# Idle-time TensorE products ahead of seven stages, and a rebuilt expert mixture in a one-core tower kernel

### What is the reference?

```python
h = h + _L1_ffn_ref(_layernorm(h, axis=-1), router_w, w1, b1, w2, b2)   # 8192 nodes, 64 features, 8 experts

logits = tokens @ router_w.T
probs = softmax(logits)
rw, re = top_k(probs, 2)
rw = rw / max(rw.sum(-1), 1e-12)
combine = zeros((N, E)).at[arange(N), re].set(rw)
out = tokens
for e in range(NUM_EXPERTS):
    h = gelu(tokens @ w1[e] + b1[e])
    y = h @ w2[e] + b2[e]
    out = out + combine[:, e:e + 1] * y
```

### What was edited?

A new helper issues bf16 products of 512 columns on a spare PSUM bank from a zeroed tile; nothing reads what they leave. They are put ahead of waits in seven stages. In the mixture the first products and Gelus of eight groups are moved into the normalising and routing phase, one group after every second step. The second product takes the hidden values as the stationary operand, so that it comes out by node and goes straight to `h`; ScalarE's copy, the third product, and the reads of gate rows into `lines` are gone. The second biases are applied before the loop by eight products of turned gates with a block-diagonal operand, and VectorE adds each to `h`.

```diff
@@ -64,6 +64,12 @@
             c.used.clear()
 
 
+def stay_busy(nc, c, spare, n):
+
+    for _ in range(n):
+        nc.tensor.matmul(spare, c.ident_b[:, 0:spare.shape[0]], c.idle[:, :], start=True, stop=True)
+
+
 class Done:
 
 
@@ -91,6 +97,7 @@
             nc.gpsimd.memset(c.ident[:, :], 0.0)
             nc.gpsimd.memset(c.upper[:, :], 1.0)
             nc.gpsimd.memset(c.zeros[:, :], 0.0)
+            nc.gpsimd.memset(c.idle[:, :], 0.0)
             nc.gpsimd.memset(c.ones[:, :], 1.0)
             nc.gpsimd.iota(c.iota_i[:, :], [[1, P]], base=0, channel_multiplier=0)
             done.add(nc.gpsimd.iota(c.part_i[:, :], [[P, 2]], base=0, channel_multiplier=1))
@@ -413,6 +420,7 @@
 
             @block.tensor
             def _(pe):
+                stay_busy(nc, c, num_ps[0][:, :, :].rearrange("p b d -> p (b d)"), 40)
                 pe.wait_ge(cleared, 2)
                 pe.wait_ge(e_ready, 2)
                 for dh in range(2):
@@ -1177,6 +1185,7 @@
 
             @block.tensor
             def _(pe):
+                stay_busy(nc, c, node_ps[1][:, :], 20)
                 for s in range(BATCH):
                     for half in range(2):
                         pe.wait_ge(hot_ready, 2 * s + half + 1)
@@ -1325,6 +1334,7 @@
 
                 pe.sem_inc(copied, 2)
                 pe.sem_inc(read, 2)
+                stay_busy(nc, c, turn_ps[1][:, :, :].rearrange("d a p -> d (a p)"), 100)
                 if n:
                     pe.wait_ge(loaded, 16)
                 with pe.Fori(0, LOOPS) as i:
@@ -1431,6 +1441,7 @@
 
             @block.tensor
             def _(pe):
+                stay_busy(nc, c, turn_ps[0][:, :, :].rearrange("d a p -> d (a p)"), 44)
                 pe.wait_ge(normed, 1)
                 for n in range(N):
                     last = nc.tensor.transpose(turn_ps[n // 4][:, n % 4], x[:, n], c.ident[:, :])
@@ -1595,6 +1606,8 @@
                 with pe.Fori(TURN_AT // 2 + 1, COL_GROUPS // 2) as i:
                     for half in range(2):
                         look_up(half, 2 * i + half)
+                pe.wait_ge(taken, COL_GROUPS + 1)
+                stay_busy(nc, c, row_ps[0][:, 0:4].rearrange("p a n -> p (a n)"), 104)
 
             @block.gpsimd
             def _(pool):
@@ -1858,13 +1871,17 @@
 
             @block.tensor
             def _(pe):
+                spare = y_ps[3][:, :, :].rearrange("p a d -> p (a d)")
+                stay_busy(nc, c, spare, 22)
                 pe.wait_ge(part_ready, 1)
                 for k in range(3):
                     last = nc.tensor.transpose(part_ps[:, k], part[:, k], c.ident[:, :])
                 last.then_inc(turned, 1)
+                stay_busy(nc, c, spare, 16)
                 pe.wait_ge(lines_ready, 1)
                 nc.tensor.transpose(back_ps[:, 0], open_max[:, 1:P + 1], c.ident[0:ROW, 0:ROW])
                 nc.tensor.transpose(back_ps[:, 1], open_sum[:, :], c.ident[0:ROW, 0:ROW]).then_inc(turned_back, 1)
+                stay_busy(nc, c, spare, 8)
                 pe.wait_ge(back_ready, 1)
                 pe.sem_inc(hot_free, 2)
                 with pe.Fori(0, TILES // N8 // 2) as i:
@@ -2108,7 +2125,7 @@
 
     E, N = EXPERTS, TILES // T4
     PAIRS, WIDE = E // 2, T4 * P
-    EARLY, BROAD, LINES, EXP_AFTER = 8, 4, 4, 4
+    EARLY, BROAD = N // 2, 4
     RING_H = EARLY + 1
     with Stage(nc, c) as ctx:
         sb, ps, sem = ctx.sb, ctx.ps, ctx.sem
@@ -2118,39 +2135,41 @@
         logits, gates, rank = sb("logits", [P, TILES, E]), sb("gates", [P, TILES, E]), sb("rank", [P, TILES, E])
         top, sx = sb("top", [P, TILES]), sb("sx", [P, 2, TILES, E])
         router_w, w1_sb, b1_sb = sb("router_w", [P, E]), sb("w1_sb", [P, PAIRS, P]), sb("b1_sb", [P, PAIRS])
-        w2_sb, back_w = sb("w2_sb", [P, PAIRS, D]), sb("back_w", [P, D])
+        w2_sb, bias_w = sb("w2_sb", [P, PAIRS, D]), sb("bias_w", [P, P // E, D])
         hid = sb("hid", [P, RING_H, PAIRS, WIDE])
         broad = sb("broad", [P, BROAD, PAIRS, WIDE])
         centred, square = (broad[:, 2 * j:2 * j + 2].rearrange("p a b n -> p (a b n)").rearrange("p (t d) -> p t d", d=D) for j in range(2))
         gate_t = sb("gate_t", [TILES, E, P])
-        lines = sb("lines", [P, LINES, WIDE])
+        gate_b = sb("gate_b", [P, TILES * E // P, P])
         hid_ps = [ps(f"hid_ps{j}", [P, WIDE]) for j in range(PAIRS)]
-        sum_ps = [ps(f"sum_ps{j}", [D, T4, P]) for j in range(2)]
-        back_ps = [ps(f"back_ps{j}", [P, T4, D]) for j in range(2)]
+        turn_ps = [ps(f"turn_ps{j}", [P, T4, P]) for j in range(2)]
+        sum_ps = [ps(f"sum_ps{j}", [P, T4, P]) for j in range(2)]
+        bias_ps = [turn_ps[j][:, :, :].rearrange("p a (b d) -> p (a b) d", d=D) for j in range(2)]
         loaded, bias_in, cleared, step, staged, turned, added, copied, projected, read = (
             sem(n) for n in ("loaded", "bias_in", "cleared", "step", "staged", "turned", "added", "copied", "projected", "read"))
         ask, told, gates_ready, gates_turned, gates_laid, gates_sent = (
             sem(n) for n in ("ask", "told", "gates_ready", "gates_turned", "gates_laid", "gates_sent"))
-        hid_done, hid_read, gated, summed, sum_read, backed, finished, stored = (
-            sem(n) for n in ("hid_done", "hid_read", "gated", "summed", "sum_read", "backed", "finished", "stored"))
+        hid_done, hid_read, gated, summed, finished, stored, parts_turned, parts_laid, biased, bias_added, x_cleared = (
+            sem(n) for n in ("hid_done", "hid_read", "gated", "summed", "finished", "stored", "parts_turned", "parts_laid", "biased", "bias_added", "x_cleared"))
         broad_in = [sem(f"broad_in{j}") for j in range(BROAD)]
-        line_in = [sem(f"line_in{j}") for j in range(LINES)]
         norm = Norm(nc, ctx, "norm", TILES, D)
 
         with nc.Block() as block:
 
             @block.gpsimd
             def _(pool):
-                nc.gpsimd.memset(x_t[D:P, :, :], 0.0).then_inc(cleared, 1)
-                nc.gpsimd.memset(lines[D:P, :, :], 0.0).then_inc(cleared, 1)
+                nc.gpsimd.memset(x_t[D:P, :, :], 0.0).then_inc(x_cleared, 1)
+                pool.wait_ge(x_cleared, 1)
+                nc.gpsimd.memset(bias_w[:, :, :], 0.0).then_inc(cleared, 1)
 
             @block.sync
             def _(sp):
                 load_all(sp, [(router_w[0:D, :], w["router_t"]), (w1_sb[0:D, :, :], w["moe_w1"]), (b1_sb[:, :], w["moe_b1"])], loaded)
                 for j in range(2):
                     sp.dma_start(w2_sb[j * D:(j + 1) * D, :, :], w["moe_w2"][j * D:(j + 1) * D, :, j * D:(j + 1) * D]).then_inc(loaded, 16)
-                sp.wait_ge(cleared, 4)
-                sp.dma_start(back_w[D:D + E, :], w["moe_b2"]).then_inc(bias_in, 16)
+                sp.wait_ge(cleared, 2)
+                for t in range(P // E):
+                    sp.dma_start(bias_w[t * E:(t + 1) * E, t], w["moe_b2"]).then_inc(bias_in, 16)
                 sp.wait_ge(gates_laid, 2)
                 sp.dma_start(gate_rows.rearrange("e (t p) -> t e p", p=P), gate_t[:, :, :]).then_inc(gates_sent, 16)
                 sp.wait_ge(gates_sent, 16)
@@ -2162,9 +2181,6 @@
                         sp.dma_start(broad[j * D:(j + 1) * D, g % BROAD],
                                      gate_rows.rearrange("(o a j) n -> j o a n", o=1, j=2)[j, :, :, cols].to_broadcast([D, PAIRS, WIDE])
                                      ).then_inc(broad_in[g % BROAD], 16)
-                    if g >= LINES:
-                        sp.wait_ge(backed, g - LINES + 1)
-                    sp.dma_start(lines[D:D + E, g % LINES], gate_rows[:, cols]).then_inc(line_in[g % LINES], 16)
 
             @block.tensor
             def _(pe):
@@ -2173,7 +2189,7 @@
                     if u >= 2:
                         pe.wait_ge(copied, u - 1)
                     for k in range(T4):
-                        last = nc.tensor.transpose(sum_ps[u % 2][:, k], stage[:, u % 2, k], c.ident[:, :])
+                        last = nc.tensor.transpose(turn_ps[u % 2][0:D, k], stage[:, u % 2, k], c.ident[:, :])
                     last.then_inc(turned, 1)
 
                 def project(u):
@@ -2181,7 +2197,7 @@
                     if u >= 2:
                         pe.wait_ge(read, u - 1)
                     for k in range(T4):
-                        last = nc.tensor.matmul(back_ps[u % 2][:, k, 0:E], x_t[:, u * T4 + k], router_w[:, :], start=True, stop=True)
+                        last = nc.tensor.matmul(sum_ps[u % 2][:, k, 0:E], x_t[:, u * T4 + k], router_w[:, :], start=True, stop=True)
                     last.then_inc(projected, 1)
 
                 def up(g, j):
@@ -2191,47 +2207,48 @@
 
                 def down(g):
                     if g >= 2:
-                        pe.wait_ge(sum_read, g - 1)
-                    for j in range(PAIRS):
-                        if j % 2 == 0:
-                            pe.wait_ge(gated, 2 * g + j // 2 + 1)
```

(91 more changed lines are left out.)

### Where does the old version spend its time?

The page is one execution under the profiler, slowest core; times in us unless marked ns, Lnnn a source line. Parts: engine busy times, 40 slices in busy tenths (PEclk is TensorE's granted clock), DMA queues, the critical chain, the costliest instruction groups (busy, mean ns, idle before and its releaser), DMA issues. The chain is left out here.

```text
span 2736.6 us, 61577 instructions
## 1 busy us (share of the span) xinstructions
PE 2202.6 (80%) x25379; PEld 1721.5 (63%) x25379; DVE 2108.4 (77%) x4446; ACT 1385.5 (51%) x2070; POOL 279.3 (10%) x306
## 2 busy tenths in 40 slices
PE   2688889457878785797999999999938848995879
PEld 1455568456667633497999999999927634332634
DVE  2899989988888547558999999999961874666424
ACT  0333459456767101365678777778713425334332
POOL 0000000000000550170000000000027310111000
PEclk9999999778989697898999999999957878997589
DMA  2799980000000000223223232333230000000056
GB/s 85 231 288 294 284 248 6 0 1 1 1 0 9 28 19 1 70 79 131 85 108 123 107 130 107 124 108 137 94 116 9 1 1 1 0 0 4 1 121 163
DMA packets 101940, 226.87 MB, mean 83 GB/s; under 512 B 23926, under 2 KB 56566, under 8 KB 98936
## 3 DMA queue, kind: packets, MB, share of 16 engines
q1 hardware_dynamic: 91064, 195.08, 22.9%
q10 hardware_dynamic: 4608, 27.27, 2.5%
q0 software_dynamic: 6144, 3.03, 0.6%
HBM read 186.88 MB, written 38.40 MB: 82 GB/s over the span
## 5 line engine op out<-in xcount | busy, mean ns | idle before, releaser
L1576 PE MATMUL s_row_ps<-s_table,s_hot 128*128 128x96 bf16 x18432 | 793.4, 207 | 43.5 <-DVE s_hot L1662 22.9
L1576 PEld LDWEIGHTS s_row_ps<-s_table,s_hot 128*128 128x128 bf16 x18432 | 791.6, 98 | 45.2 <-issue 27.6
L272 PE MATMUL s_dist_ps<-s_gap,s_pick 128*128 128x256 f32 x2048 | 497.9, 395 | 20.4 <-ACT s_gap L288 20.4
L288 ACT ACTIVATE s_gap<-s_query,s_negkey 128x256 f32<-128x256 f32 x1024 | 428.9, 503 | 142.2 <-PE s_dist_ps L272 131.4
L272 PEld LDWEIGHTS s_dist_ps<-s_gap,s_pick 128*128 128x128 f32 x2048 | 387.2, 195 | 127.6 <-ACT s_gap L288 51.9
L1674 DVE COPY_PREDICATED s_got<-s_masks,s_row_ps 128x128 f32<-128x128 uint8 x1536 | 316.5, 294 | 52.0 <-PE s_row_ps L1576 49.6
L1621 ACT ACTIVATE s_hot<-s_square,ones 128x2048 bf16<-128x2048 bf16 x128 | 255.5, 1996 | 99.7 <-PE s_row_ps L1576 99.1
L1615 ACT ACTIVATE s_square<-s_code,s_minus_name 128x2048 bf16<-128x2048 f16 x128 | 255.7, 1999 | 35.7 <-DMA s_code<-code_row 28.5
L1662 DVE TENSOR_SCALAR s_hot<-s_code,s_code_name 128x2048 bf16<-128x2048 f16 x256 | 180.1, 744 | 4.3 <-DMA s_code<-code_row 4.3
L667 DVE SCALAR_TENSOR_TENSOR s_kept<-s_hi,s_half_p,s_row_ps 128x1024 f16<-128x1024 uint8 x128 | 163.0, 1274 | 1.1 <-PE s_row_ps L694 1.1
L1843 POOL DMA_INDIRECT s_mine<-slot_rows,s_end_i x64 | 65.1, 1018 | 813.3 <-POOLq L1552 794.1
(11 more groups left out here) (476 smaller groups left out, 2830.8 us busy)
## 6 DMA issues: line engine op xcount, KB each, us to landing
s_lo<-lo_row SPq DMA_DIRECT2D x128, 512.0 KB, 5.5
s_code<-code_row SPq DMA_DIRECT2D x128, 512.0 KB
slot_rows<-s_rows ACTq DMA_DIRECT2D x16, 1536.0 KB, 5.3
s_hi<-hi_row SPq DMA_DIRECT2D x256, 64.0 KB, 4.1
s_broad<-gate_rows SPq DMA_DIRECT2D x32, 512.0 KB, 8.1
s_words_i<-in_tokens SPq DMA_DIRECT2D x1, 4096.0 KB, 11.7
start_rows<-zeros SPq DMA_DIRECT2D x1, 4096.0 KB
s_dst_rows<-start_rows SPq DMA_DIRECT2D x1, 4096.0 KB, 12.1
```

Of the source, the lines that this page charges most:

```text
L272: nc.tensor.matmul(self.dist_ps[row % 2][:, :], self.pick[:, HALF - 1 - u:3 * HALF - 1 - u], self.gap[:, n % self.AHEAD], start=False, sto ...
L288: self.nc.scalar.activation(self.gap[:, n % self.AHEAD], self.query[:, row // 4], ACT.Relu, bias=self.negkey[:, n:n + 1]).then_inc(self.ga ...
L1576: last = nc.tensor.matmul(row_ps[half][:, k, 0:SLOTS * GF], hot[:, half, m, k * P:(k + 1) * P], table[:, s, m].rearrange("p k f -> p (k f) ...
```

### How fast was the old version?

| what | us |
|---|---|
| measured, median of 3 (range) | 2762.05 (2752.73 to 2764.82) |
| profiled execution, its own time | 2738.42 |
| its span in the trace | 2736.6 |
| mean granted TensorE clock, share of full | 0.901 |
| graph layer's end: search for each node's row (128-column transposes and 40-column products) | 2038.8 to 2085.5 |
| mixture: turning and routing of 16 groups | about 2534 to 2584.5 |
| mixture: first comparison of the router's scores | 2584.50 |
| mixture: gates turned on TensorE | 2614.93 |
| mixture: first second product | 2629.74 |
| mixture: last product ends | 2733.95 |

### What did the forecast say?

TensorE was taken to bound the mixture's loop. The mixture's 25 us, row search's 4 us and other stages' 6 us, less 1 us of overrun, made 34 us less: 2728 us, range 2706 to 2746 us.

### Did it help?

Run time went down by 1.2%.

The kernel after took 2721.86 us at the median of its first session, against 2757.39 us for the kernel before: a ratio of 0.9880 (95% interval 0.9848 to 0.9911), or 33 us less. One of its four executions took 10805.7 us; it is left out of the ratio but counts in that median, which is 2719.89 us for the other three. In a second session it took 2723.71 us against 2753.88, a ratio of 0.9901 (0.9876 to 0.9926), or 27 us less. Savings in us are worked out here from the ratios on record; the plain medians lie 35.5 and 30.2 us apart.

The account below looks back on a forecast made before the run.

Parts of the forecast that it names:

- the 9 us forecast outside it: Stages outside the mixture: 4 us gain in the row search, about 6 us in other stages, less 1 us of overrun.
- TensorE's third product is gone from a loop without gaps: Mixture's loop: by-node second product takes about 3.6 us a group as now; the third product goes, 16 x 0.93 = 15 us.
- Half clock at the loop's start: Mixture's loop: first loop products, at half clock before, give about 2 us more as bias products fill most of the wait.
- Routing with first products in it: Ahead of the loop: steps fall from 3.18 to 2 us, first products add 3.5 us every second step; phase keeps 50 us.
- The charge for the biases: Mixture: bias products and VectorE's additions hide mostly in the 14 us wait for the gates' way through DRAM; 1 us charged.
- Row search: Row search, eight steps: 5.8 us per step at half clock could be 3.7, at most 17 us; 4 us gain taken.
- 40 idle products: A stage outside the mixture: 40 idle products outlast a wait of 9.5 us, costing 1 us.
- The other stages: Stages outside the mixture and the row search: idle products give about 6 us.
- The way to a slower kernel: Several stages: idle products outlast waits, and half clock lengthens the interleaved phase by 25 us: 2775 us; chance of slower 0.02.

### Why was the prediction right in its time, and where its steps failed?

The forecast of 2728 us with a range of 2706 to 2746 held the 2721.86 us that were measured. The forecast gain was 34 us, and 33 us were timed. In part that is luck. The mixture gave 21.9 us in the traces where 25 were forecast, and the 9 us forecast outside it aren't found there: three stretches lost more than five others won. What makes up the rest of the timed 27 to 33 us isn't shown.

**The main cause: TensorE's third product is gone from a loop without gaps.** The prediction said that the by-node second product costs what the by-feature one did, about 3.6 us a group, and that the third product's 0.93 us goes: 15 us. The by-node product takes 3.52 us against 3.58, a group takes 7.01 us against 8.05, and the loop went from 104.2 to 89.7 us. With work of the third product's size put back, for which nothing waits, the loop took 105.2 us and the kernel 2741.35 us. In the same session a kernel without it took 2725.38 us, which also had its idle products in the mixture alone. With the rebuilt mixture and no idle products at all, the ratio to the kernel before was 0.9919 (0.9893 to 0.9945): 22 of the 27 to 33 us.

**Half clock at the loop's start: wrong sign.** The prediction counted 2 us more because the bias products would keep TensorE going through most of the wait for the gates. They last 7.68 us, and TensorE then stood idle for 5.70 us. The granted clock was 0.50 from 2626 to 2633, and the first second products and first products of the loop took 7.09 and 5.21 us, where 6.46 and 3.70 us stood before. Without idle products the bias products lasted 10.31 us and the wait behind them only 3.05 us, and the loop still began with 7.09 us. So a shorter wait alone didn't mend it. A steady group is 1.04 us shorter with first products and about 1.1 without (3.52 against 4.61); over 16 groups that is some 17 us, of which this start takes about 2.

**Routing with first products in it: right in kind, 5 us off in size.** It was said to stay at 50 us, and it took 55.1. The prediction's own terms don't give 50: 16 bare steps at 2 us and seven groups of first products at 3.5 us ahead of the last step make 56.5 us. A pair of steps takes 6.80 us, of which 3.5 are first products, so a bare step takes 1.65 us and the 2 us were too high. That would be 51 us; the first group of first products, at half clock (6.37 us), and the steps before it took the rest. The phase grew by 4.9 us and the way from its end to the turned gates shrank by 13.4, so the gates were turned 8.5 us earlier, where 9 were forecast. Putting the first products back behind the routing cost 7.0 us of kernel time, and 6.1 us up to the first second product.

**The charge for the biases.** The prediction charged 1 us for the bias products and VectorE's additions; the way from the turned gates to the loop grew by 2.2 us.

**Row search: the step that failed.** The prediction took 4 us of gain for it, and 1 us of loss for 40 idle products outlasting a 9.5 us wait elsewhere. Those 40 outlasted nothing: they lasted 8.79 us, and the products behind them began as soon as their operand was ready. In place of it, 22 idle products held the part transposes back: VectorE waited 6.98 us, the stretch before them grew from 35.7 to 42.4 us, and only one step of the search ran at full clock. The search's own stretch won 2.6 us, so the two together lost 4.1 us where a gain of 4 was forecast. Another 100 idle products held the norm stage back by about 4 us, and 44 held the graph norm's transposes back by 3.5 us. The mistake was to compare the idle products with the whole wait that the profile lists, when a part of it lies ahead of the stage's start (12.53, 14.78 and 6.84 us in the kernel after). In a new stage they start late, and the first ones run at half clock: 22 took 7.67 us, where 16 right behind them took 3.62. By the Trainium skill, page "TensorE: Matmul & The Clock Gate", section "Step-by-step: what each phase is for", products stay in program order; the trace agrees, as no transpose passed an idle product.

**The other stages** were forecast at 6 us of gain. Over eight traces and the whole way outside the mixture, the row search with it, five stretches won 12.2 us and three lost 14.1. The idle products alone in the kernel before gave a ratio of 0.9973 (0.9948 to 0.9999). The kernel after is at 0.9880 and 0.9901 in two sessions, the one without them at 0.9919 (0.9893 to 0.9945). These intervals overlap, so their net worth isn't settled.

**The way to a slower kernel** named idle products that outlast their waits and a clock that falls during the interleaved products. The first came true three times, for 14.1 us. The second didn't: with the first products in it the phase ran at full clock after at most one slow group, even without a single idle product ahead of it (a pair of steps again 6.80 us).

### What carries over to other kernels?

In a loop where TensorE has no gaps, count its instructions: here a second product that comes out in the final orientation made a third product of 0.93 us per group needless, and that was worth its full length. Real work moved between short products held the clock through 55 us of routing, after one slow group, where 92 idle products ahead of the same steps held it for two steps. Size idle products by the time from the stage's start to the moment the operand is ready, and not by the whole idle time in the profile; in a stream that runs in order, every one too many is paid in full.

### What did the runs show of the hardware?

At the distance weights the products of 8 columns didn't hold the clock, though TensorE had no gap: 128 of them took 27.1 us without idle products ahead and 23.1 us with 40. In the kernel after (length, busy us by engine, granted clock, DMA share, GB/s):

```profile
928.20:932.00 3.80, 3.80 (x35) 3.80 (x35) 3.16 (x4) 0.00 (x0) 3.19 (x3) 1.00 0.03 9
932.00:936.00 4.00, 4.00 (x23) 4.00 (x22) 0.62 (x1) 0.00 (x0) 3.08 (x4) 0.55 0.10 25
936.00:951.50 15.50, 15.50 (x75) 15.50 (x74) 0.00 (x0) 0.00 (x0) 11.84 (x13) 0.50 0.12 29
```

In the row search the clock fell at the start of the second step, after a first step in which TensorE was busy for 2.40 of 3.75 us. At half clock it is busy for about 4.5 of the 5.8 us of a step, and the clock stays at 0.50.

```profile
2044.70:2048.45 3.75, 2.40 (x25) 2.26 (x26) 2.30 (x2) 1.01 (x1) 3.14 (x3) 1.00 0.07 7
2048.45:2049.40 0.95, 0.93 (x10) 0.66 (x9) 0.00 (x0) 0.42 (x1) 0.65 (x2) 0.57 0.03 6
```

The kernel before varies by 27 us between executions (2737.89 to 2764.82 us). Only one of them is traced, so where it varies isn't shown. Over the eight traces the mixture's first transpose came between 2533.3 and 2548.2 us, and this didn't follow the idle products (2533.3 and 2547.0 us in two kernels without any ahead of that stage). Two traces of the kernel after have it at 2536.6 and 2542.9 us. One pair of profiles showed 18.5 us where the timed runs gave 27 to 33.
